# First pass of a Mamba tower by chunks in separate PSUM banks, with parameters packed by the host

## The edit

The host lays the small parameters out in two arrays (`tok_par` and `mix_par`, one load each) and the padded projection to step size, B and C in a third (`tok_xp`, one load for each layer). The embedding gathers of all sequences are issued ahead of the building of the selection matrix, and the load of the projection waits for the first four. The preparation of the first pass no longer uses the shared functions: both transposes, the three convolution chunks and the three step-size projections have banks of their own, and SiLU, the softplus, `xdt` and the first `dbu` go chunk by chunk. The step size is copied out of PSUM ahead of B and of the pieces of C. The softplus's subtraction, on GpSimd before, is on VectorE in the first pass. The copies of the gate, and the scaling of the second sequence's tokens, come on ScalarE after the first two decays, ahead of the third. Two clearings on VectorE and an unused function are gone. All later passes keep their code.

```diff
-        A_tok = sb("A_tok", [P, LAYERS, NC, NS], f32)
-        cw_tok = sb("cw_tok", [P, LAYERS, NC, K], f32)
-        cb_tok = sb("cb_tok", [P, LAYERS, NC], f32)
-        D_tok = sb("D_tok", [P, LAYERS, NC], f32)
-        dtb_tok = sb("dtb_tok", [P, LAYERS, NC], f32)
-        nw_tok = sb("nw_tok", [HK, LAYERS, 2], f32)
-        A_mix = sb("A_mix", [P, NC, NS], f32)
-        cw_mix = sb("cw_mix", [P, NC, K], f32)
-        cb_mix = sb("cb_mix", [P, NC], f32)
-        D_mix = sb("D_mix", [P, NC], f32)
-        dtb_mix = sb("dtb_mix", [P, NC], f32)
-        nw_mix = sb("nw_mix", [P, NC], f32)
-        lnp = sb("lnp", [P, 2, 2], f32)
+        def packed(name, shapes):
+            buf = sb(name, [P, sum(int(np.prod(shape)) for shape in shapes)], f32)
+            at_col, parts = 0, []
+            for shape in shapes:
+                n = int(np.prod(shape))
+                a = buf[:, at_col:at_col + n]
+                at_col += n
+                if len(shape) == 2:
+                    a = a.rearrange("p (a b) -> p a b", a=shape[0])
+                if len(shape) == 3:
+                    a = a.rearrange("p (a b c) -> p a b c", a=shape[0], b=shape[1])
+                parts.append(a)
+            return buf, parts
+        tok_par, (A_tok, cw_tok, cb_tok, D_tok, dtb_tok, nw_tok) = packed(
+            "tok_par", ((LAYERS, NC, NS), (LAYERS, NC, K), (LAYERS, NC), (LAYERS, NC), (LAYERS, NC), (LAYERS, 2)))
+        mix_par, (A_mix, cw_mix, cb_mix, D_mix, dtb_mix, nw_mix, lnp) = packed(
+            "mix_par", ((NC, NS), (NC, K), (NC,), (NC,), (NC,), (NC,), (2, 2)))
+        nw_tok = nw_tok[0:HK]
...
-            sp.wait_ge(s("xp_cleared"), 1)
+            load(tok_par[:, :], t["tok_par"])

             def projections(lay):
-                xw = t["L0_tok_x_proj_w"][lay].rearrange("(c p) n -> p c n", p=P)
-                for k in range(1, 4):
-                    load(xp[:, :, k * 2 * NS:(k + 1) * 2 * NS], xw[:, :, R:R + 2 * NS], "x_w_loaded")
-                load(xp[:, :, 0:R], xw[:, :, 0:R], "x_w_loaded")
+                load(xp[:, :, :], t["tok_xp"][lay], "x_w_loaded")
                 load(dt_w[:, :], t["L0_tok_dt_proj_w"][lay], "x_w_loaded")
...
-            for l in range(LAYERS):
-                load(A_tok[:, l], t["L0_tok_A_log"][l].rearrange("(c p) n -> p c n", p=P))
-                load(cw_tok[:, l], t["L0_tok_conv_w"][l].rearrange("(c p) o k -> p c (o k)", p=P))
-                load(cb_tok[:, l], t["L0_tok_conv_b"][l].rearrange("(c p) -> p c", p=P))
-                load(D_tok[:, l], t["L0_tok_D"][l].rearrange("(c p) -> p c", p=P))
-                load(dtb_tok[:, l], t["L0_tok_dt_proj_b"][l].rearrange("(c p) -> p c", p=P))
-                load(nw_tok[:, l], t["L0_tok_norm_w"][l].rearrange("(a p) -> p a", p=HK))
             input_weights(0)
+            sp.wait_ge(first_gathered, 16 * TT)
             projections(0)
             output_weights(0)
             spread_b_rows(0)
-            load(A_mix[:, :, :], t["L0_attn_A_log"].rearrange("(c p) n -> p c n", p=P), "mix_par_loaded")
-            load(cw_mix[:, :, :], t["L0_attn_conv_w"].rearrange("(c p) k -> p c k", p=P), "mix_par_loaded")
-            for dst, name in ((cb_mix, "conv_b"), (D_mix, "Dskip"), (dtb_mix, "dt_bias"), (nw_mix, "norm_w")):
-                load(dst[:, :], t["L0_attn_" + name].rearrange("(c p) -> p c", p=P), "mix_par_loaded")
+            load(mix_par[:, :], t["mix_par"], "mix_par_loaded")
             for k, name in enumerate(("L0_attn_ln_w", "L0_attn_ln_b")):
-                col = t[name].rearrange("(k o) -> k o", o=1)
-                load(lnp[:, 0, k:k + 1], col[0:P, :], "mix_par_loaded")
-                load(lnp[0:DM - P, 1, k:k + 1], col[P:DM, :], "mix_par_loaded")
-                load(lnp[DM - P:P, 1, k:k + 1], col[P:DM, :], "mix_par_loaded")
                 load(lnr[:, k, :], t[name].rearrange("(o k) -> o k", o=1).to_broadcast([P, DM]), "mix_par_loaded")
...
             for j in range(SEQS * TT):
                 g.indirect_dma_start(out=h[:, j, :], out_offset=None, in_=t["L0_tok_emb"][:, :],
                                      in_offset=bass.IndirectOffsetOnAxis(ap=ids[:, j:j + 1], axis=0)).then_inc(first_gathered if j < TT else gathered, 16)
-                if j == TT - 1:
-
-                    g.memset(sel, 0.0)
-                    for blk in (1, 2, 3):
-                        pool.drain()
-                        g.affine_select(out=sel, in_=sel, compare_op=ALU.not_equal, fill=1.0,
-                                        base=-32 * blk - NS, pattern=[[-1, NS], [0, P]], channel_multiplier=1)
-                    pool.drain().then_inc(s("sel_made"), 1)
+            g.memset(sel, 0.0)
+            for blk in (1, 2, 3):
+                pool.drain()
+                g.affine_select(out=sel, in_=sel, compare_op=ALU.not_equal, fill=1.0,
+                                base=-32 * blk - NS, pattern=[[-1, NS], [0, P]], channel_multiplier=1)
+            pool.drain().then_inc(s("sel_made"), 1)
...
-            softplus_rest(0)
-            xdt_product(0)
-            dbu_product(0, 0)
+            for c in range(NC):
+                pool.wait_ge(s("first_delta"), c + 1)
+                g.tensor_tensor(xdt_t[:, c, :], delta2[:, 0, c, :], u1[:, c, :], ALU.mult)
+                pool.drain()
+                if c == 0:
+                    pool.wait_ge(s("b_loaded0"), 16)
+                g.tensor_tensor(dbu_slot(0)[:, c, :], xdt_t[:, c, :], b_rows[:, 0:T], ALU.mult).then_inc(s("first_dbu"), 1)
+            pool.drain().then_inc(s("dbu_done"), 1)
             dbu_product(0, 1)
...
             def decays(it, n, c):
                 k = NC * (NS * it + n) + c
-                if n == 0 and c == 0:
+                if it == 0 and n == 0:
+                    act.wait_ge(s("first_delta"), c + 1)
+                elif n == 0 and c == 0:
                     act.wait_ge(s("delta_ready"), it + 1)
...
             exp_and_ln()
+            act.wait_ge(s("A_clamped"), 1)
+            A(A_tok, A_tok, ACT.Exp).then_inc(s("A_exp"), 1)
+            act.wait_ge(s("ident_made"), 1)
+            skip_matrix(0)
             square_tokens(0)
             scale_tokens(0)
-            act.wait_ge(s("A_clamped"), 1)
-            A(A_tok[:, :, :, :], A_tok[:, :, :, :], ACT.Exp).then_inc(s("A_exp"), 1)
-            skip_matrix(0)
-            for n in range(5):
-                prepare(0, n)
+            for a in range(2):
+                act.wait_ge(s("xn_turned"), a + 1)
+                A(xnT[:, a, :], bank(5 + a, 0, HK), ACT.Copy, scale=nw_tok[:, 0, a:a + 1]).then_inc(s("xnT_ready"), 1)
             nc.scalar.preload_act_table_set("silu_and_others")
-            silu_u(0)
+            for c in range(NC):
+                act.wait_ge(s("xr_done"), c + 1)
+                A(xc[:, c, :], bank(c), ACT.Identity, scale=cw_tok[:, 0, c, K - 1:K], bias=cb_tok[:, 0, c:c + 1]).then_inc(s("xr_copied"), 1)
+            for c in range(NC):
+                act.wait_ge(s("taps_done"), c + 1)
+                A(u1[:, c, :], xc[:, c, :], ACT.Silu).then_inc(s("first_u"), 1)
             exp_and_ln()
-            for n in range(5, NS):
-                prepare(0, n)
+            act.wait_ge(s("bc_done"), 1)
+            A(dtT, bank(5, 0, R), ACT.Copy).then_inc(s("dt_copied"), 1)
+            A(b_row, bank(5, 2 * NS, 3 * NS), ACT.Copy).then_inc(s("b_row_ready"), 1)
+            A(pieces[:, 0, :], bank(5), ACT.Copy).then_inc(s("pieces_high"), 1)
+            for c in range(NC):
+                act.wait_ge(s("dtp_done"), c + 1)
+                bias = dtb_tok[:, 0, c:c + 1]
+                A(sp_e[:, c, :], bank(c), ACT.Abs, bias=bias)
+                A(sp_r[:, c, :], bank(c), ACT.Relu, bias=bias).then_inc(s("dtp_copied"), 1)
+                act.drain()
+                A(sp_e[:, c, :], sp_e[:, c, :], ACT.Exp, scale=-1.0)
+                act.drain()
+                A(sp_u[:, c, :], sp_e[:, c, :], ACT.Identity, bias=one)
+                act.drain()
+                A(sp_l[:, c, :], sp_u[:, c, :], ACT.Ln).then_inc(s("first_logs"), 1)
             decays(0, 0, 0)
             decays(0, 0, 1)
+            for c in range(NC):
+                act.wait_ge(s("z_done"), c + 1)
+                A(zs2[:, 0, c, :], bank((6, 0, 1)[c]), ACT.Copy).then_inc(s("z_copied"), 1)
+            square_tokens(1)
+            scale_tokens(1)
...
-            v.memset(xp, 0.0).then_inc(s("xp_cleared"), 1)
-            v.memset(xr_pad[:, :, :], 0.0)
...
-            def taps(chunks, cw, ks):
-
-                for k in ks:
-                    for c in chunks:
-                        last = v.scalar_tensor_tensor(xc[:, c, :], xr_pad[:, c, k:k + T], cw(c, k), xc[:, c, :], ALU.mult, ALU.add)
-                    if k > 0:
-                        dve.drain()
-                return last
...
                 for c in range(NC):
                     dve.wait_ge(s("decay_ready"), NC * i + c + 1)
-                    if c == 0:
+                    if i == 0:
```

(132 more changed lines are left out.)

## The computation

```python
def _mamba_block(x, in_proj_w, conv_w, conv_b, x_proj_w, dt_proj_w, dt_proj_b, A_log, D, out_proj_w):
    xz = x @ in_proj_w
    xr, res = jnp.split(xz, 2, axis=-1)
    xc = causal_conv(xr, conv_w)                     # 4 taps, one filter per channel
    xr = silu(xc + conv_b)
    A = -jnp.exp(A_log)
    dt, Bm, Cm = jnp.split(xr @ x_proj_w, [DT_RANK, DT_RANK + D_STATE], axis=-1)
    delta = jax.nn.softplus(dt @ dt_proj_w + dt_proj_b)
    y = _selective_scan(xr, delta, A, Bm, Cm, D)     # h = exp(delta*A)*h + delta*B*u;  y = C.h + u*D
    return y * jax.nn.silu(res) @ out_proj_w

x = emb[input_ids]
for i in range(N_LAYER):
    x = x + _mamba_block(_rmsnorm(x, norm_w[i]), ...)
```

## The kernel as it stood

| | before |
|---|---|
| median of 3 runs | 1643.29 us (1641.41 to 1643.35) |
| profiled execution | 1643.82 us, span 1642.0 us |
| mean granted TensorE clock | 0.89 |
| PE, busy | 1260.3 us (77%) |
| DVE, busy | 1310.0 us (80%) |
| ACT, busy | 965.8 us (59%) |
| POOL, busy | 1213.0 us (74%) |
| DMA packets | 26318, of these 14393 under 512 B |

### Its profile

How to read it: one execution, slowest core, us unless ns; L and a number is a source line. 1 busy time by engine, 2 the same in 40 slices (tenths; PEclk the granted TensorE clock), 3 DMA queues, 4 the chain that set the end, 5 groups by cost and what they waited for, 6 DMA issues and landing times. The chain is left out here.

```text
span 1642.0 us, 15187 instructions
## 1 busy us (share of the span) xinstructions
PE 1260.3 (77%) x4344; PEld 599.1 (36%) x4371; DVE 1310.0 (80%) x1435; ACT 965.8 (59%) x1581; POOL 1213.0 (74%) x701
## 2 busy tenths in 40 slices
PE   3577886877878687886655659998998989899464
PEld 1232433323333332433224524344444534454333
DVE  2388988888898888988978737789788778888567
ACT  3566675665657556674623467675575567556174
POOL 5479879797887969879847528698679669888241
PEclk8699999899998989989996669998999999899767
DMA  4302010120202002020014200000000000000001
GB/s 66 109 22 81 1 78 26 52 71 0 78 33 78 27 4 94 6 78 26 0 57 157 78 1 1 0 1 1 1 1 1 1 1 1 1 1 1 9 1 38
DMA packets 26318, 52.59 MB, mean 32 GB/s; under 512 B 14393, under 2 KB 20289, under 8 KB 21377
## 3 DMA queue, kind: packets, MB, share of 16 engines
q1 hardware_dynamic: 25472, 50.12, 8.9%
q0 software_dynamic: 768, 1.57, 0.5%
HBM read 49.85 MB, written 1.84 MB: 31 GB/s over the span
## 5 line engine op out<-in xcount | busy, mean ns | idle before, releaser
L659 ACT ACTIVATE ps<-delta,A_tok 128x512 f32<-128x512 f32 x384 | 257.4, 685 | 138.9 <-DVE decay L1086 87.9
L489 POOL TENSOR_TENSOR dbu<-xdt,decay 128x512 f32<-128x512 f32 x192 | 243.3, 1280 | 91.1 <-ACT decay L877 87.5
L439 POOL TENSOR_TENSOR dbu<-xdt,arena 128x1536 f32<-128x1536 f32 x86 | 303.8, 3533 | 0.1
L1545 PE MATMUL ps<-arena,ident 128*128 128x512 f32 x512 | 266.5, 646 | 10.0 <-DVE arena L1091 10.0
L1297 DVE TENSOR_TENSOR_SCAN hs<-ps,dbu 128x512 f32<-128x512 f32 x192 | 228.3, 1209 | 12.3 <-ACT ps L869 9.4
L877 ACT ACTIVATE decay<-ps,rmax 128x512 f32<-128x512 f32 x192 | 131.1, 683 | 116.7 <-PE ps L1673 110.0
L1086 DVE TENSOR_TENSOR_SCAN hs<-ps,dbu 128x512 f32<-128x512 f32 x129 | 148.6, 1203 | 19.2 <-ACT ps L659 12.0
L869 ACT ACTIVATE ps<-delta,A_mix 128x512 f32<-128x512 f32 x192 | 131.6, 686 | 54.5 <-DVE hs L1297 53.6
L1086 DVE TENSOR_TENSOR_SCAN decay<-ps,dbu 128x512 f32<-128x512 f32 x129 | 148.9, 1203 | 10.6 <-ACT ps L659 9.9
L1545 PEld LDWEIGHTS ps<-arena,ident 128*128 128x128 f32 x512 | 103.2, 205 | 122.7 <-issue 113.2
L439 POOL TENSOR_TENSOR decay<-xdt,arena 128x1536 f32<-128x1536 f32 x42 | 147.8, 3518 | 0.0
(11 more groups left out here) (261 smaller groups left out, 2932.8 us busy)
## 6 DMA issues: line engine op xcount, KB each, us to landing
arena<-b_scratch SPq DMA_DIRECT2D x32, 1024.0 KB, 4.8
xdt<-in_L_attn_W_in SPq DMA_DIRECT2D x3, 1536.0 KB, 6.7
decay<-in_L_attn_W_in SPq DMA_DIRECT2D x3, 1536.0 KB, 6.8
out<-h SPq DMA_DIRECT2D x4, 384.0 KB, 2.6
arena<-in_L_tok_in_proj_w SPq DMA_DIRECT2D x2, 576.0 KB, 6.5
zs<-in_L_ffn_w_in SPq DMA_DIRECT2D x1, 768.0 KB, 9.4
arena<-in_L_tok_out_proj_w SPq DMA_DIRECT2D x2, 288.0 KB, 4.0
decay<-in_L_attn_W_in SPq DMA_DIRECT2D x1, 576.0 KB, 4.1
```

The source lines that it names most:

```text
L439: g.tensor_tensor(dbu_slot(i), xdt_t, row.to_broadcast([P, NC, T]), ALU.mult).then_inc(s("dbu_done"), 1)
L489: g.tensor_tensor(dbu[:, u % 2, c, :], xdt_m[:, c, :], b_m[:, c, :], ALU.mult).then_inc(s("m_dbu_done"), 1)
L659: A(bank(decay_bank(n, c)), delta2[:, it % 2, c, :], ACT.Exp, scale=A_tok[:, it // SEQS, c, n:n + 1]).then_inc(s("decay_ready"), 1)
L1545: last = mm(bank(c), ident[:, :], prod[:, n % 2, c, :], start=False, stop=n == NS - 1)
```

## Measured

Change in run time: -1.4%.

| | before | after |
|---|---|---|
| median | 1643.32 us (4 runs, 1641.41 to 1643.37) | 1618.99 us (4 runs, 1618.60 to 1619.08) |
| profiled execution, span | 1643.82 us, 1642.0 us | 1618.60 us, 1616.8 us |
| mean granted TensorE clock | 0.89 | 0.895 |
| DMA packets | 26318 (14393 under 512 B) | 16269 (3960 under 512 B) |

The ratio is 0.9859 (95% interval 0.9847 to 0.9872): 24.3 us faster, where 21.8 were forecast.

A forecast was written before the change was run, and what follows sets the result against it. The prediction took the first pass before the first scan, which nothing overlaps, as shifting everything behind it; savings of 23.3 us less 1.5 for the scans gave net 21.8, so 1621.5 us, range 1614 to 1629.

The forecast's parts named there:

- The parameter loads: Before the first pass's gathered rows are used: two arrays and a later projection load should give back about 3 us.
- The preparation by chunks, the rest of the sum: First pass from transposes to first input product: savings of about 1, 3.4, 3.6, 2.7 and 9.6 us.
- transposes: Start of the first pass: giving the two transposes a bank each saves about 1 us.
- convolution with SiLU: First pass: three convolution chunks back to back (7.0 us) and SiLU of the last (0.6) save 3.4 us.
- projection: First projection to step size, B, C: only two of six matmuls stay behind the last chunk, saving 3.6 us.
- step size with softplus up to its last logarithm: First pass: step size copied first, in three banks, with softplus by chunks, saves 2.7 us.
- The last chunk from its logarithm to its input product: First pass: 14.1 us full-width chain becomes three VectorE operations and two GpSimd products, 4.5 us with gaps; saves 9.6.
- The gate copies on ScalarE ahead of the third decay: First scans: gate copies and second sequence's token scaling ahead of the third decay make the scans gain about 1.5 us less.
- The rival, a slower TensorE clock later: Later phases: PE's 17% of the 279 us last-ending chain stretches by a tenth, about 1649 us; slower given 0.03.

## Looking back

### Why the prediction was right

The main cause: the preparation of the first pass has nothing running beside it, and it became shorter by almost exactly what the kernel gained. VectorE's product of scan output and gate, which ends a pass (the first gate, for the first pass), starts at 150.55 us instead of 174.44, 23.89 us earlier; from there the seven further passes take 671.69 us in both kernels; the median falls by 24.3 us, from 1643.32 to 1618.99. The forecast was 1621.5 us, with a range of 1614 to 1629, from a sum of 21.8.

- *The parameter loads, forecast 3 us.* Right: the gathered rows are used 3.56 us earlier, at 12.81. With the separate loads put back, and without the wait of the projection's load for the gathers, the rows came at 16.07, 3.26 us later, and the first gate 4.09 us later, so the 10,000 packets that are gone have little further effect on the first pass; which of the two parts matters more was not separated. The total of that run, 1620.67 us, doesn't show the loss, since the changed kernel took 1617.90 to 1620.09 in its three sets of runs, none of them beside this one. The forecast counted four weight loads beside the gathers; the trace has seven, of four weights. The Trainium skill, "DMA: Bandwidth & Descriptors", section "Rules for kernel authors", says that a transfer whose last dimension isn't contiguous becomes one descriptor per element. The trace agrees for the loads of one value per channel: packets of 4 bytes fell by 5184, from 8633 to 3449, and these loads hold 4736 values. The other half of the fall, from 14393 to 3960 packets under 512 B, is rows of 16 to 128 bytes that are contiguous, which that rule doesn't cover.
- *The preparation by chunks, the rest of the sum.* Right in kind: with the old preparation put back alone the kernel took 1636.29 us, where the kernel before took 1640.59, and its first gate started at 168.09, 17.5 us later than in the changed kernel. The four terms (transposes, convolution with SiLU, projection, step size with softplus up to its last logarithm) were forecast at 1, 3.4, 3.6 and 2.7 us and measured at 1.0, 3.3, 4.3 and 2.4; the first and the last stood in the sum without a working.
- *The last chunk from its logarithm to its input product, forecast 9.6 us saved.* Mis-sized: 7.2. The sum took a third of the old times for three VectorE operations and two GpSimd products, 4.5 us with gaps; it took 6.97 (45.08 to 52.05). The chunked order lets GpSimd multiply one chunk while VectorE finishes the next, and the two hold each other up: VectorE's operations of 0.69 us took 1.60 to 1.76. When GpSimd was kept idle until the third chunk was ready, all took 0.69 and the stretch to the last step size fell from 4.23 to 2.26 us, so about 2.0 of the missing 2.5 us are this blocking; the rest are operations on a chunk that took more than a third of the full width's time (0.69 against 1.76 us, 1.27 against 3.42). Each long operation ends about 0.55 us behind a GpSimd product (48.54 behind 47.99), while the scans, which take one input from PSUM, kept 1.17 us each beside GpSimd. The Trainium skill, "SBUF — State Buffer", section "SBUF: two separate sides", says that a VectorE operation with two SBUF inputs and a GpSimd operation that reads SBUF share a port pair, and that the later one waits for the whole of the other. The trace agrees, by the operations that end just behind the products and by the scans that don't wait.
- *The gate copies on ScalarE ahead of the third decay, forecast to cost 1.5 us.* Wrong in sign: from the complete input product to the third scan's end 2.0 us more were gained. The copies, and the token scaling with them, held the third scan up by only 0.36 us (52.05 to 52.41). And the sum counted up to the complete input product and then took the scans as before, but two of the three scans (2.34 us) now run before the last product is there. When all three were made to wait for it, the third scan ended 2.72 us later, 0.73 of them from steps ahead of the scans, and the first gate came 2.73 us later.
- These two errors partly cancel (-2.4 and +3.5), so that the total came this close is in part luck; of the rest most is in the projection (+0.7) and the gathers (+0.6).
- *The rival, a slower TensorE clock later, 1649 us.* It did not come: the mean granted clock is 0.895 against 0.89, and the chain's share of TensorE is 17% in both.
- *The order of gathers and selection matrix*, for which the sum has no term, made no difference that the totals show: 1619.56 us with the matrix back among the gathers, 1620.09 without, on one chip.

The size carries a reserve. In three later sets of runs, on three chips, the kernel before took 1640.59, 1640.31 and 1639.67 us; in two of these the changed one was run too, with 1620.09 and 1617.90, ratios of 0.9878 and 0.9866, that is 20 to 22 us. A second trace of the kernel before shows why in part: its third projection took 1.98 us instead of the 3.75 of the trace that the forecast was read from, since the granted clock still stood at 1.00 (2.4 GHz) where it had fallen to 0.50 (1.2 GHz) in the other, and its first gate came 2.9 us earlier. The gain of 24.3 us contains such a slow pass of the kernel before.

### What to carry to other kernels

A stage that nothing runs beside is read step by step, and each step that is shortened shifts all behind it; an instant at its end (here the first gate) measures it better than the total, which also carries the spread of the later stages (the stretch behind the last gate took 790.0 to 795.9 us over ten traces). That instant isn't exact either: the first gate of the changed kernel started between 150.55 and 152.05 us in three traces, so an effect below about 1.5 us can't be read from one. Where full-width work is cut into chunks, the sum must follow each engine to the instant at which the steady order begins, not one chain to its product: two scans left the path, and two engines that had taken turns began to overlap and to block each other. A serial stretch's matmul times from one trace should be taken with a second trace beside them, since the clock granted to them varied from run to run.

### What was not expected of the hardware

VectorE's operations with two SBUF inputs took 0.69 us alone and 1.60 to 1.76 beside GpSimd's products, and GpSimd's own product 1.53 us instead of 1.26 when VectorE's operation was already running; the waiting shows as a longer duration, not as idle time.

GpSimd's drain behind the gathers seems to last until they have landed. With the matrix behind four gathers its first selection began at 13.16 us, just after ScalarE was released by the gathered rows at 12.83, although the clearing ahead of it had ended at 12.12; in the kernel before the clearing ended at 11.91, the rows were used at 16.37 and the selection began at 16.70. Between later selections the same drain takes 0.19 us. No run took the gathers away to test it.

The granted clock fell to 0.50 in the first pass at an instant that differed between two runs of the same kernel: in one it was 0.52 from 31 to 32 us, in the other still 1.00 up to 33. The same four matmuls took 3.75 us in the one and 1.98 us in the other.
